# Output projection: six tiles inside the last attention step, weight block two in x's buffer, loads started by score counts

## What was changed

Six tiles are woven into units 240 to 255 in place of four, at 10 or 11 matmuls a unit, with up to six of them ahead of `av` in odd units. The first 28 chunks of tiles 6 and 7 and the last chunks of all tiles follow after the loop. Weight block 1 goes into 2,048 columns of each token tile's residual area in `XB` instead of `R`'s upper half, and its four loads are started by the score count (245, 248, 251, 254). The upper half then takes weight block 2, the lower half block 3, and so on. The residual's block 0 is started at score count 242, its block 1 at 256; the spilled tiles lie in `XB` too.

```diff
 
+def wo_upto(u):
+    return 0 if u <= 240 else ((u - 240) * 21) // 2
+
+
+WOT, WOK = 6, 28
+
+
 FILL_AT = [LEAD]
...
 
-WO0_ORDER = (4, 5, 6, 7, 0, 1, 2, 3)
-WO0_BANK = {4: 6, 5: 7, 6: 0, 7: 1, 0: 2, 1: 3, 2: 4, 3: 5}
+WO0_ORDER = (3, 4, 5, 0, 1, 2, 6, 7)
+
+
+def blk_of(o):
+    return 0 if o == 0 else (o + 1) % 2
+
+
+def wcount(o):
+    if blk_of(o):
+        return o // 2 + 2
+    return 3 if o == 0 else (o + 5) // 2
 
...
         Rf = R[:, :].bitcast(F32)
+        XBf = XB[:, :].bitcast(F32)
 
...
         def part(t):
-            a = PART0 // 2 + t * 512
-            return Rf[:, a:a + 512]
+            a = t * 2048 + 512
+            return XBf[:, a:a + 512]
+
+        def wchunk(o, kc):
+            if o == 1:
+                a = (kc // 4) * D + 2048 + (kc % 4) * 512
+                return XB[:, a:a + 512]
+            return wblk(blk_of(o), kc, 0, 512)
 
         def stg(t, off, n):
-            a = (t % 2) * 4096 + off
+            a = WB0 // 2 + (t % 2) * 4096 + off
             return Rf[:, a:a + n]
...
         s_w = [[sem(f"w_in{b}_{c}") for c in range(4)] for b in range(2)]
+        s_w1x = [sem(f"wo1_in{c}") for c in range(4)]
         s_xo = [sem(f"xown_in{c}") for c in range(4)]
...
                     mm = t.matmul(bank(6 + tt % 2), dview[:, kc, tt * 128:(tt + 1) * 128],
-                                  wblk(0, kc, 0, 512), start=(kc == 0), stop=(kc == 27))
+                                  wchunk(0, kc), start=(kc == 0), stop=(kc == 27))
                     if kc == 27:
...
                     filler(lo, mid)
-                    if u >= 240:
-                        wo_partial((u - 240) * 7, (u - 240) * 7 + 5)
+                    w0, w1 = wo_upto(u), wo_upto(u + 1)
+                    wm = min(w1, w0 + 6)
+                    wo_partial(w0, wm)
                     av((u - AVLAG) // 2)
                     filler(mid, hi)
-                    if u >= 240:
-                        wo_partial((u - 240) * 7 + 5, (u - 240) * 7 + 7)
+                    wo_partial(wm, w1)
                 else:
                     filler(lo, hi)
-                    if u >= 240:
-                        wo_partial((u - 240) * 7, (u - 240) * 7 + 7)
-
-            def wo_mm(ob, tt, bk, k0, k1):
+                    wo_partial(wo_upto(u), wo_upto(u + 1))
+
+            def wo_mm(ob, tt, k0, k1, first=0, last=31):
                 for kc in range(k0, k1):
-                    mm = t.matmul(bank(bk), dview[:, kc, tt * 128:(tt + 1) * 128],
-                                  wblk(ob % 2, kc, 0, 512), start=(kc == k0), stop=(kc == k1 - 1))
-                    if tt == 7 and kc in (7, 15, 23):
+                    mm = t.matmul(bank(tt), dview[:, kc, tt * 128:(tt + 1) * 128],
+                                  wchunk(ob, kc), start=(kc == first), stop=(kc == last))
+                    if tt == 7 and ob > 0 and kc in (7, 15, 23):
                         mm.then_inc(s_wf, 1)
                 return mm
 
-            def wo_open(tt, bk):
-                for kc in range(28):
-                    t.matmul(bank(bk), dview[:, kc, tt * 128:(tt + 1) * 128],
-                             wblk(0, kc, 0, 512), start=(kc == 0), stop=False)
-
-            def wo_close(tt, bk):
-                for kc in range(28, 32):
-                    mm = t.matmul(bank(bk), dview[:, kc, tt * 128:(tt + 1) * 128],
-                                  wblk(0, kc, 0, 512), start=False, stop=(kc == 31))
-                mm.then_inc(s_wj, 1)
-
-            t.wait_ge(s_spd, 3)
-            wo_open(4, 6)
+            t.wait_ge(s_spd, 5)
+            wo_mm(0, 6, 0, 28)
             av(126)
-            t.wait_ge(s_spd, 4)
-            wo_open(5, 7)
+            t.wait_ge(s_spd, 6)
+            wo_mm(0, 7, 0, 28).then_inc(s_wf, 3)
             av(127)
             t.wait_ge(s_exp, NU)
-            wo_open(6, 0)
-            t.wait_ge(s_dcp, NP)
-            wo_close(4, 6)
-            wo_close(5, 7)
-            wo_close(6, 0)
-            wo_mm(0, 7, 1, 0, 32).then_inc(s_wj, 1)
-            for tt in range(4):
-                wo_mm(0, tt, WO0_BANK[tt], 28, 32).then_inc(s_wj, 1)
+            for tt in WO0_ORDER:
+                if tt == 3:
+                    t.wait_ge(s_dcp, NP - 1)
+                if tt == 2:
+                    t.wait_ge(s_dcp, NP)
+                wo_mm(0, tt, 28, 32, first=0 if tt > 5 else 28).then_inc(s_wj, 1)
+            for c in range(4):
+                t.wait_ge(s_w1x[c], 16)
             for ob in range(1, 8):
                 for tt in range(8):
                     if ob == 1:
-                        prev = [x for x in WO0_ORDER if WO0_BANK[x] == tt][0]
-                        t.wait_ge(s_wev, WO0_ORDER.index(prev) + 1)
+                        t.wait_ge(s_wev, WO0_ORDER.index(tt) + 1)
                     else:
                         t.wait_ge(s_wev, (ob - 1) * 8 + tt + 1)
-                    if tt == 0:
+                    if tt == 0 and ob > 1:
                         for c in range(4):
-                            t.wait_ge(s_w[ob % 2][c], 16 * (3 + ob // 2))
-                    wo_mm(ob, tt, tt, 0, 32).then_inc(s_wj, 1)
+                            t.wait_ge(s_w[blk_of(ob)][c], 16 * wcount(ob))
+                    wo_mm(ob, tt, 0, 32).then_inc(s_wj, 1)
 
...
                 for c in range(4):
-                    t.wait_ge(s_w[ob % 2][c], 16 * (7 + ob // 2))
+                    t.wait_ge(s_w[blk_of(ob + 8)][c], 16 * wcount(ob + 8))
                 for tt in range(8):
...
                         zst = dview[:, kc, tt * 128:(tt + 1) * 128]
-                        mm = t.matmul(bank(m % 6), zst, wblk(ob % 2, kc, 0, 512),
+                        mm = t.matmul(bank(m % 6), zst, wchunk(ob + 8, kc),
                                       start=(kc == 0), stop=False)
...
                     evict(n)
-                if u >= 240:
-                    for tt in range(4):
-                        if (u - 240) * 7 < 28 * (tt + 1) <= (u - 239) * 7:
-                            spill(tt)
+                for tt in range(6):
+                    if wo_upto(u) < 28 * (tt + 1) <= wo_upto(u + 1):
+                        spill(tt)
             d_copy(126)
...
                     tt = WO0_ORDER[tt]
-                    bk = WO0_BANK[tt]
-                else:
-                    bk = tt
+                bk = tt
                 z = zt(tt, ob * 512, 512)
                 v.wait_ge(s_res[ob], 16)
-                if ob == 0 and tt < 4:
+                if ob == 0 and tt < 6:
                     v.wait_ge(s_spd, tt + 1)
                     v.tensor_add(part(tt), bank(bk), part(tt)).then_inc(s_wa, 1)
-                    v.wait_ge(s_wa, tt + 1)
+                    v.wait_ge(s_wa, o + 1)
                     v.tensor_add(z, part(tt), z).then_inc(s_wev, 1)
...
 
+            g_.wait_ge(s_sc, 242)
             res_load(0)
+            for c in range(4):
+                g_.wait_ge(s_sc, 245 + 3 * c)
+                g_.dma_start(out=XB[:, c * 8192:(c + 1) * 8192].rearrange("p (t c) -> p t c", c=D)[:, :, 2048:4096],
+                             in_=wo_r[1][:, c * SLOT:(c + 1) * SLOT].rearrange("p (t c) -> p t c", c=2048),
+                             max_dma_last_dim=8192).then_inc(s_w1x[c], 16)
+            g_.wait_ge(s_sc, NU)
             res_load(1)
             g_.wait_ge(s_av, NP)
             for c in range(4):
-                chunk_load(1, c, wo_r[1])
+                chunk_load(1, c, wo_r[2])
+            g_.dma_start(out=bb, in_=bb_l, max_dma_last_dim=8192).then_inc(s_lora, 16)
+            g_.dma_start(out=R[:, CA0:CA0 + DC * CAW], in_=ca_l, max_dma_last_dim=8192).then_inc(s_lora, 16)
+            for c in range(4):
+                ob_chunk_used(0, c)
+                chunk_load(0, c, wo_r[3])
+            g_.wait_ge(s_wev, 8)
             res_load(2)
-            g_.dma_start(out=bb, in_=bb_l, max_dma_last_dim=8192).then_inc(s_lora, 16)
-            g_.wait_ge(s_wev, 8)
-            g_.dma_start(out=R[:, CA0:CA0 + DC * CAW], in_=ca_l, max_dma_last_dim=8192).then_inc(s_lora, 16)
-            for o in range(2, 16):
+            res_load(3)
+            g_.wait_ge(s_wj, 16)
+            res_load(4)
+            for o in range(4, 16):
                 for c in range(4):
                     ob_chunk_used(o - 2, c)
-                    chunk_load(o % 2, c, wo_r[o] if o < 8 else w_r[o - 8])
-                if o + 1 < 8:
+                    chunk_load(blk_of(o), c, wo_r[o] if o < 8 else w_r[o - 8])
+                if o < 7:
                     res_load(o + 1)
```

## What the kernel has to compute

```python
# x: (2, 4096, 4096); 32 query heads, 8 key/value heads of 128; window of 1024 keys
q, k, v = rope(x @ wq), rope(x @ wk), x @ wv
attn    = softmax(where(in_window, q @ k.T * 128**-0.5, min))   # per head
x = layernorm(x + (attn @ v) @ wo)                              # the output projection: wo is 4096 x 4096
r = argmax(softmax(x @ gate_w.T + gate_b))                      # a rank of 8, 16, 32 or 64 for each token
x = layernorm(x + x @ W.T + b + prob[r] * (x @ A[:R[r]].T @ B[:, :R[r]].T))
```

## Baseline

| what | value |
|---|---|
| time, median of 3 runs (lowest to highest) | 2221.79 us (2218.98 to 2227.68) |
| the profiled execution's own time | 2238.14 us |
| its span (slowest core, core 2) | 2236.6 us |
| spans of the eight cores | 2198.4 to 2236.6 us |
| mean granted TensorE clock of the cores | 0.980 to 0.986 |
| busy on core 2: PE / DVE / ACT | 93% / 44% / 26% of the span |

### One profiled run, no edit

The page is one execution under the profiler, slowest core; times in us unless marked ns, Lnnn a source line. Parts: engine busy times, 40 slices in busy tenths (PEclk is TensorE's granted clock), DMA queues, the critical chain, the costliest instruction groups (busy, mean ns, idle before and its releaser), DMA issues.

```text
span 2236.6 us, 31074 instructions; the slowest of 8 cores (2198.4 to 2236.6 us)
## 1 busy us (share of the span) xinstructions
PE 2081.5 (93%) x10688; PEld 1007.6 (45%) x10688; DVE 990.5 (44%) x2408; ACT 581.5 (26%) x990; POOL 117.9 (5%) x177
## 2 busy tenths in 40 slices
PE   6799789999999999999998687999999999999997
PEld 2344334445555444555554243444444444444443
DVE  0110006777787777878777653111113331111124
ACT  0220015545555545555555330000000000000002
POOL 4000000000000000000000000000000000000000
PEclk9999989999999999999999899999999999999999
DMA  9993955788977878887888749755547943333307
GB/s 152 170 151 58 169 95 101 122 133 136 138 130 134 134 125 125 140 136 127 133 132 148 123 80 166 136 94 94 95 76 128 175 79 75 71 72 72 71 21 298
DMA packets 407450, 269.29 MB, mean 120 GB/s; under 512 B 358272, under 2 KB 366592, under 8 KB 405248
## 3 DMA queue, kind: packets, MB, share of 16 engines
q0 software_dynamic: 49744, 162.11, 42.3%
q1 hardware_dynamic: 357552, 105.20, 26.7%
HBM read 324.24 MB, written 16.78 MB: 152 GB/s over the span
## 4 chain that ended last, share of the span: by engine, by line
PE 62%; DMA 16%; DVE 9%; issue 6%; another core or an unknown queue 4%; ACT 2%; DVEq 1%; SPq 0%; ACTq 0%; POOL 0%; POOLq 0%
PE PS L413 20%; PE PS L348 17%; DMA R<-R 12%; PE PS L267 9%; PE PS L250 8%; PE PS L322 4%; DVE PS L542 3%; DMA KV<-R 2%; DVE PS L539 2%; DMA R<-wo_r 1%; DVE R L557 1%; ACT R L473 1%; DVE PS L547 1%; PE PS L301 1%
## 5 line engine op out<-in xcount | busy, mean ns | idle before, releaser
L267 PE MATMUL PS<-XB,R 128*128 128x512 bf16 x2816 | 669.6, 381 | 1.7 <-ACT R L447 1.7
L413 PE MATMUL PS<-R,KV 128*128 128x512 bf16 x2048 | 460.9, 380 | 1.6 <-DVE XB L605 1.6
L348 PE MATMUL PS<-R,KV 128*128 128x512 bf16 x1840 | 399.2, 380 | 11.9 <-DMA R<-wo_r 11.9
L267 PEld LDWEIGHTS PS<-XB,R 128*128 128x128 bf16 x2816 | 266.9, 98 | 257.8 <-issue 7.2
L473 ACT ACTIVATE R<-PS,nmax 128x1152 bf16<-128x1152 f32 x256 | 311.9, 1218 | 246.2 <-DVE rcp L555 206.4
L250 PE MATMUL PS<-XB,R 128*128 128x512 bf16 x1280 | 289.6, 388 | 50.8 <-DMA R<-wquad 29.9
L413 PEld LDWEIGHTS PS<-R,KV 128*128 128x128 bf16 x2048 | 200.7, 98 | 244.3 <-issue 4.2
L348 PEld LDWEIGHTS PS<-R,KV 128*128 128x128 bf16 x1840 | 180.4, 98 | 230.4 <-issue 14.5
L250 PEld LDWEIGHTS PS<-XB,R 128*128 128x128 bf16 x1280 | 125.8, 99 | 214.2 <-issue 74.0
L547 DVE TENSOR_SCALAR_CACHE_REDUCE PS<-PS,nmid 128x256 f32<-128x256 f32 (+6 forms) x224 | 199.8, 892 | 44.1 <-DVE PS L542 44.1
L322 PE MATMUL PS<-R,KV 128*128 128x256 bf16 x1152 | 151.4, 278 | 66.0 <-DMA R<-R 49.9
(11 more groups left out here) (72 smaller groups left out, 1236.7 us busy)
## 6 DMA issues: line engine op xcount, KB each, us to landing
R<-wsl POOLq DMA_DIRECT2D x44, 1024.0 KB, 9.2
R<-wo_r POOLq DMA_DIRECT2D x32, 1024.0 KB, 16.8
R<-w_r POOLq DMA_DIRECT2D x32, 1024.0 KB, 14.3
R<-wquad POOLq DMA_DIRECT2D x16, 1024.0 KB, 44.0
y<-R SPq DMA_DIRECT2D x16, 1024.0 KB, 5.2
XB<-xt POOLq DMA_DIRECT2D x16, 512.0 KB, 35.7
XB<-xt POOLq DMA_DIRECT2D x4, 2048.0 KB, 24.8
XB<-xo POOLq DMA_DIRECT2D x8, 1024.0 KB, 26.2
```

The source lines that it names most:

```text
L267: mm = t.matmul(bank(6 + n % 2), slot_w(i, kc), XB[:, kc * 1024 + half * 512:kc * 1024 + half * 512 + 512], start=(kc == 0), stop=(kc == D ...
L348: mm = t.matmul(bank(bk), dview[:, kc, tt * 128:(tt + 1) * 128], wblk(ob % 2, kc, 0, 512), start=(kc == k0), stop=(kc == k1 - 1))
L413: mm = t.matmul(bank(m % 6), zst, wblk(ob % 2, kc, 0, 512), start=(kc == 0), stop=False)
```

## Timing with the edit

Run time went down by 0.79%.

The changed kernel took 2204.33 us (median of 9 runs) against 2223.23 us for the kernel before, a ratio of 0.9921 with a 95% interval of [0.9904, 0.9938]: faster by 0.8%, 17 to 19 us. The profiled execution took 2199.04 us, its slowest core 2197.3 us (core 2 again; all cores 2181.9 to 2197.3 us).

The account below looks back on a forecast made before the run. TensorE was taken to bound the kernel, with gains only where PE idles near the output projection. Terms summed 14 + 12 - 3 + 8 - 7 - 2 = 22 us faster, giving 2200 us, range 2186 to 2214.

Parts of the forecast that it names:

- The wait for block 1 goes: After output block 0: PE's 11.9 us wait for weight block 1 vanishes, with about 2 us of slow clock; 14 us gained.
- 56 matmuls, 12 us, leave the stretch behind the loop: Behind the loop: 2 x 28 matmuls move into the last step, taking 12 us from that stretch.
- They lengthen the step by 3 us: Last step: moved matmuls fill idle time only partly, 6.7 us of PE work against a 6.5 us chain; about 3 us lost.
- The first wait of 12.8 us shrinks by 8 us: Start of last step: av's wait for a probability transpose shrinks as residual blocks load later; 8 of 12.8 us gained.
- Sharing the DMA with block 1's loads costs 7 us: Last step: weight block 1 (4 MB) shares the DMA with transposes at share near 1.1; 7 us of new av waits.
- The additions of six spilled tiles cost 2 us: Before block 1's first tile finds its bank free: closing six spilled tiles, two additions each, costs about 2 us.
- The prediction's way to a loss: Last step: paced loads delay every transpose past av's slack, 26 us more, 2226 us; slower by over 0.5% given 0.06.

## Afterwards

### Why the prediction was right in the main, and which of its terms were off

The cause of the gain is the pair, not either part. Weight block 1 of the output projection is loaded during the last attention step instead of after its last value product, which takes away the wait behind output block 0 (9.0 us as a mean of the cores, 5.4 to 11.9). The loads delay the transposes of that step, so that TensorE waits there for the transposes that its value products read; in these waits the 56 matmuls of two more tiles cost next to nothing. From the step's first woven matmul to the second layer the time went from 495.8 to 477.8 us (482.1 in a second trace). With four tiles and the early load it is 488.3 to 489.6 us, with six tiles and a late load 488.4 us, with four tiles and a late load 491.4 us: the early load alone is worth 2 to 3 us, the weave alone 3 us, both together 9 to 14 us over the kernel that has neither (one or two traces of eight cores each). The remaining 4.4 us come from what else the change holds, above all the residual blocks that are held back; that part was not taken apart further.

The prediction was 2200 us, within 2186 to 2214, and 22 us less than before; 2204.33 us were measured, 18.9 us less. On another chip the changed kernel's two times (2223.2 and 2224.1 us) gained far less over the kernel before (2223.1 to 2230.0 us); in the trace from there two cores had one long wait each (17.0 and 15.8 us), the slowest core was late before the change acts, and the stretch from the step to the second layer was 13.7 us shorter than in the one trace of the kernel before. Such long waits are not rare: in four traces of kernels that load block 1 early under the score counts, with four tiles or six, four of 32 cores have one of 15.8 to 24.3 us. Term by term:

- *The wait for block 1 goes, 11.9 us and 2 us of slow clock behind it: +14.* The mechanism was right, the size was not. 11.9 us is the slowest core's wait; the mean of the eight is 9.0. And the clock's part is hardly won. The first 32 weight loads of block 1 take 8.8 us before and 8.4 us after, as means of the cores, against 6.9 us for each later 32; on core 2 the granted clock of block 1's first 6 us is 0.71 before and 0.72 after, a mix of its lower level (1.2 GHz) and full speed (2.4 GHz). Ahead of them TensorE had stood idle 11.9 us before and only 2.4 us after. With four tiles and the early load there is no idle time at that place, the clock is 1.00 and the first 32 take 6.9 us.
- *56 matmuls, 12 us, leave the stretch behind the loop.* Right: undoing this alone made that stretch 9.4 to 9.9 us longer. That is the 12 us, less the additions' 2.4 us of waiting and 1.5 us of lower clock (the 8.4 less the 6.9 above), and with 1.1 to 1.2 us of waits for transposes that come back behind the loop when only four tiles are woven.
- *They lengthen the step by 3 us, because TensorE's work for a pair of units (6.7 us) passes the length of the chain (6.5 us).* By its own figures this is 1.6 us for the eight pairs of the step, not 3. Where the loads are late, the weave costs 1.9 us (53.3 to 55.2), and TensorE is then busy for 54.4 of 56 us on core 2, as the prediction had it. For the kernel as changed the step named the wrong bound. Where the loads are early, the step with six tiles (63.8 and 68.3 us) and with four (65.8 and 64.9) cannot be told apart, because the transposes that the value products wait for set it: the wait for them is 13.6 and 13.8 us with four tiles and 6.9 and 10.0 with six, as means of the cores.
- *The first wait of 12.8 us shrinks by 8 us, as the residual's loads are held back.* With four tiles and a late load the step did become 9.7 us shorter (63.0 to 53.3 us). What was missed is that 5.3 us of it came back behind the loop (432.8 to 438.1 us): the residual load put off until the loop's end makes the second-last value product wait 3.4 us there, and the wait for weight block 1 was 9.7 us for 9.0; the other 1.2 us were not placed. The net is 4.4 us.
- *Sharing the DMA with block 1's loads costs 7 us.* With six tiles 8.6 us in one trace (55.2 to 63.8 us), 13.1 in the other (68.3). The reason was right: with the loads the DMA share of the step is 1.03, without them 0.65, and the transposes land 9.0 us after their issue instead of 3.3 (medians on one core).
- *The additions of six spilled tiles cost 2 us.* The wait for them is 2.4 us on every core, with some 1.5 us of lower clock behind it on all eight cores of the first trace and six of the second, for which there was no term.

By place, the terms add up to a step 2 us longer and a stretch behind it 24 us shorter; 0.8 us longer (5.3 in the second trace) and 18.8 us shorter were measured. Behind the loop the mechanism held and the wait and the clock were put too high. That the step came out so near is in part luck: what the residuals give back in it and what block 1's loads cost in it were both put too low, and the weave, put at 3 us, costs nothing that these traces can tell. The prediction's way to a loss, loads that push the transposes past what the value products can wait, is real: without the score counts one such wait of 26 to 29 us stands on every core, the step takes 84.4 us, and the ratio to the kernel before is 0.9991 [0.9960, 1.0021]. The score counts keep most of it away, but not always, as the waits of 17.0 and 15.8 us on two cores show.

### What to carry to other kernels

A load that ends a wait and work that is moved ahead of that wait can be worth little alone: moving the work ahead made the wait longer (18.2 to 23.7 us instead of 6.9 to 12.1, block 1 loaded late in both), and loading early filled the stage with waits that only the moved work could use. Price the two together, by asking which engine bounds each stage once both are in. A load that is taken from one place should be followed to where it lands; with the residual held back the step was 9.7 us shorter, and 5.3 us of that came back behind it. A short wait can cost more than its length: after the 2.4 us for the additions the lower clock stood on most cores as it had after the wait that was removed. And a wait read on one core need not be the size: here the mean of the cores was three quarters of the slowest one's.

### What the runs showed of the hardware

How long a DMA transpose takes from issue to landing depended strongly here on what else was in flight. For the probability transposes (issue SPq, out of `R` into `R`) the trace gives the time from issue to landing on core 2; first in the kernel that loads block 1 after the last `av`, then in the changed kernel, then in the burst of the kernel without score counts, which holds only four of them (line numbers differ between the kernels):

```profile
L778 SPq DMA_TRANSPOSE R<-R x17: 1272/1302/2860, 1232.8 to 1288.2; - x17
DMA to landing us min/median/max: 3.2/3.3/9.1
```

```profile
L779 SPq DMA_TRANSPOSE R<-R x17: 1272/3012/5903, 1238.1 to 1299.0; - x17
DMA to landing us min/median/max: 3.3/9.0/11.0
```

```profile
L777 SPq DMA_TRANSPOSE R<-R x4: 1292/6028/23543, 1223.9 to 1259.9; - x4
DMA to landing us min/median/max: 4.7/18.0/36.0
```

Medians of 3.3, 9.0 and 18.0 us, and up to 36.0. The Trainium skill, page "DMA: Bandwidth & Descriptors", section "Issuing engines are not separate DMA queues", says that transfers from the scalar, sync and GpSimd engines run on the same 16 DMA engines and interleave. The trace agrees: beside loads queued by GpSimd a transpose queued by SyncE lands 5.7 us later (9.0 for 3.3), so being queued by another engine gave it no way past them.

Unexplained is the long wait of a value product, 17.0 us, on core 0 in the changed kernel's second trace. In its window (1262 to 1280 us) the DMA engines are busy, but move little:

```profile
1238.00:1262.00 24.00, 23.64 (x133) 12.26 (x132) 17.84 (x49) 10.32 (x19) 1.59 (x2) 0.97 1.07 143
1262.00:1280.00 18.00, 1.25 (x6) 0.39 (x4) 3.12 (x8) 1.31 (x2) 0.71 (x1) 0.64 1.19 114
```

114 GB/s at a share of 1.19, where core 2's step in the first trace of the changed kernel had 168 GB/s at 1.03. One transpose took 24.3 us there. The same happened on three other cores, two of them with four tiles; there the rate during the wait was 74 to 127 GB/s at shares of 1.18 to 1.33. On all four cores two of GpSimd's loads were in flight together for 6 to 10 us, because the earlier one took 15.9 to 19.3 us to land, where most take 8 to 12, and the next was issued by its score count before that. Whether the overlap makes the loads slow or comes of it was not tried. The granted clock was 0.64 in core 0's window, while PE had 1.25 us of work in 18 us.
